# First loads of a fused attention and mixing kernel, laid out anew over two DMA queues

## The edit

The K and Q weights go out first on ScalarE's queue. The first context goes out in two transfers on SyncE's queue, columns 0 to 511 and the rest, with a semaphore for each; unit kq00 waits for the first, kq01 for the second. The broadcast rows (512 KB as written) and the second context (768 KB), which ScalarE issued at the start, are issued by it after its part of unit kq01.

```diff
+        hT_first = sem("hT_first")
...
         def _(sp):
-            sp.dma_start(hTs[0][:], hT[0].rearrange("(c p) n -> p c n", p=P)).then_inc(hT_in[0], 16)
-            sp.dma_start(Wkq[:], w_kq).then_inc(w_in["kq"], 16)
+            first = hT[0].rearrange("(c p) n -> p c n", p=P)
+            sp.dma_start(hTs[0][:, :, 0:512], first[:, :, 0:512]).then_inc(hT_first, 16)
+            sp.dma_start(hTs[0][:, :, 512:NK], first[:, :, 512:NK]).then_inc(hT_in[0], 16)
             sp.dma_start(masks, mask[0]).then_inc(w_in["mask"], 16)
             sp.dma_start(Wvo[:], w_vo).then_inc(w_in["vo"], 16)
...
-                        if c == 0 and piece == 0:
+                        if b == 0 and c == 0 and piece == 0:
+                            pe.wait_ge(hT_first, 16)
+                        elif c == 0 and piece == (1 if b == 0 else 0):
                             pe.wait_ge(hT_in[b % 2], 16 * (b // 2 + 1))
...
         def _(act):
             act_fn = nc.scalar.activation
+            act.dma_start(Wkq[:], w_kq).then_inc(w_in["kq"], 16)
             act.dma_start(COL[:], cols).then_inc(w_in["cols"], 16)
             for dst, src in ((ident, ident_in), (bsum, bsum_in), (bfull, bfull_in)):
                 act.dma_start(dst[:], src).then_inc(w_in["const"], 16)
-            act.dma_start(ROW[:, :, :].rearrange("p r n -> p (r n)"), rows.to_broadcast([P, len(ROWS) * E]))\
-                .then_inc(w_in["const"], 16)
-            act.dma_start(hTs[1][:], hT[1].rearrange("(c p) n -> p c n", p=P)).then_inc(hT_in[1], 16)
...
                     last.then_inc(kq_hi, 1)
+                    if b == 0 and name == "kq01":
+                        act.dma_start(ROW[:, :, :].rearrange("p r n -> p (r n)"), rows.to_broadcast([P, len(ROWS) * E]))\
+                           .then_inc(w_in["const"], 16)
+                        act.dma_start(hTs[1][:], hT[1].rearrange("(c p) n -> p c n", p=P)).then_inc(hT_in[1], 16)
```

## What the kernel has to compute

```python
h = jnp.concatenate([x, latents], axis=1)          # 512 context rows, 256 tokens
q = (latents @ q_w + q_b).reshape(b, k_len, NH, DH)
kv = (h @ kv_w + kv_b).reshape(b, p + k_len, NH, DH, 2)
kmat, v = (kv[..., 0], kv[..., 1])
attn = jnp.einsum('bkhd,bnhd->bhkn', q, kmat) / DH
attn = jax.nn.softmax(jnp.where(full_mask, attn, -jnp.inf), axis=-1)
attn_out = jnp.einsum('bhkn,bnhd->bkhd', attn, v).reshape(b, k_len, H)
attn_out = attn_out @ out_w + out_b + residual     # then norm, MLP, second block
```

## The kernel as it stood

| | |
|---|---|
| time, median of 3 | 506.12 us (504.78 to 506.13) |
| span of the profiled execution | 501.5 us |
| PE, DVE, ACT, POOL busy | 86%, 65%, 43%, 21% of the span |
| first K matmul | 6.96 us |
| first issue of a spill | 13.01 us |
| first matmul of sequence 1's K | 21.43 us |
| first max matmul (pMX) | 31.06 us |
| DVE busy, 31 to 40 us | 8.04 of 9.00 us |

### Its profile

How to read it: one execution, slowest core, us unless ns; L and a number is a source line. 1 busy time by engine, 2 the same in 40 slices (tenths; PEclk the granted TensorE clock), 3 DMA queues, 4 the chain that set the end, 5 groups by cost and what they waited for, 6 DMA issues and landing times.

```text
span 501.5 us, 7172 instructions
## 1 busy us (share of the span) xinstructions
PE 432.1 (86%) x2676; PEld 262.7 (52%) x2676; DVE 324.4 (65%) x623; ACT 215.4 (43%) x417; POOL 104.7 (21%) x103
## 2 busy tenths in 40 slices
PE   4968999989988989999989999989999895964756
PEld 2722534446854544578536536845462683653534
DVE  1278676556368678865796984478975643588652
ACT  1431456665552546561625574365358231210221
POOL 8332001122100041411004142100435010023110
PEclk9985999999999989999999999999899995897797
DMA  7899916743502722200252230005210000000000
GB/s 270 273 320 291 345 48 179 222 127 127 175 16 64 182 73 63 65 3 0 65 136 55 65 107 2 0 1 128 62 42 2 1 0 1 0 0 1 1 21 21
DMA packets 24137, 44.56 MB, mean 89 GB/s; under 512 B 2436, under 2 KB 18468, under 8 KB 22952
## 3 DMA queue, kind: packets, MB, share of 16 engines
q1 hardware_dynamic: 23112, 42.58, 29.3%
q10 hardware_dynamic: 992, 1.54, 0.9%
HBM read 29.53 MB, written 14.42 MB: 88 GB/s over the span
## 4 chain that ended last, share of the span: by engine, by line
PE 65%; DVE 20%; ACT 7%; issue 3%; DMA 3%; SPq 1%; POOL 1%; ACTq 0%; DVEq 0%; POOLq 0%
PE pW L432 12%; PE pO L490 8%; DVE mx L979 8%; PE pST L473 7%; PE pMX L459 7%; PE pW L586 6%; PE pW L577 5%; ACT probs L711 4%; PE pW L515 4%; PE pW L528 3%; DVE A L936 2%; PE pW L500 2%; PE pW L440 2%; PE pW L655 1%; DVE A L963 1%
## 5 line engine op out<-in xcount | busy, mean ns | idle before, releaser
L979 DVE TENSOR_REDUCE mx<-pMX 128x1 f32<-128x512 f32 (+1 forms) x192 | 122.7, 685 | 43.9 <-PE pMX L459 43.0
L711 ACT ACTIVATE probs<-pST 128x512 f32<-128x512 f32 x192 | 104.2, 595 | 53.5 <-PE pST L473 51.0
L459 PE MATMUL pMX<-Kst,Qst 97*128 97x512 bf16 (+1 forms) x256 | 69.3, 349 | 15.6 <-DVE mx L979 12.5
L473 PE MATMUL pST<-Qst,Kst 99*128 99x256 bf16 x384 | 64.6, 279 | 3.6 <-ACT probs L711 1.6
L490 PE MATMUL pO<-probs,Vn 128*32 128x256 f32 x768 | 62.6, 398 | 0.3 <-ACT probs L711 0.3
L473 PEld LDWEIGHTS pST<-Qst,Kst 99*128 99x128 bf16 x384 | 29.9, 99 | 43.3 <-ACT probs L711 25.9
L459 PEld LDWEIGHTS pMX<-Kst,Qst 97*128 97x128 bf16 x256 | 20.9, 99 | 55.1 <-DVE mx L979 39.4
L936 DVE TENSOR_TENSOR_SCAN A<-four,COL,A 128x256 f32<-128x256 f32 x64 | 46.7, 791 | 0.3
L515 PE MATMUL pW<-hT,Wkq 128*128 128x256 f32 (+1 forms) x96 | 30.2, 467 | 7.0 <-DMA Wkq<-w_kq 7.0
L843 POOL TENSOR_TENSOR A<-A 128x1024 bf16<-128x1024 f32 x8 | 17.0, 2129 | 72.0 <-ACT A L725 72.0
L577 PE MATMUL pW<-T,Wup 128*128 128x256 f32 x128 | 29.1, 381 | 0.1
(11 more groups left out here) (139 smaller groups left out, 599.8 us busy)
## 6 DMA issues: line engine op xcount, KB each, us to landing
Kst<-k_stack SPq DMA_DIRECT2D x16, 576.0 KB
A<-v_rows SPq DMA_DIRECT2D x6, 1024.0 KB, 9.2
k_stack<-A SPq DMA_DIRECT2D x8, 576.0 KB, 3.1
k_stack<-A SPq DMA_DIRECT2D x8, 384.0 KB, 2.8
Qst<-q_stack SPq DMA_DIRECT2D x16, 192.0 KB
hT<-hT SPq DMA_DIRECT2D x3, 768.0 KB, 4.7
q_stack<-A SPq DMA_DIRECT2D x16, 128.0 KB, 3.1
Wsq<-w_sq SPq DMA_DIRECT2D x1, 2048.0 KB, 13.6
```

The lines of the kernel that those rows point to most:

```text
L459: last = mm(pMX[n % 2][:, at:at + hi - lo], Qst[s][0:R_MASK + 1, h, qt * P:(qt + 1) * P], Kst[s][0:R_MASK + 1, h, lo:hi], start=True, stop ...
L473: last = mm(pST[n % ST_BANKS][:, i, :], Kst[s][0:R_LO + 1, h, nt * P:(nt + 1) * P], Qst[s][0:R_LO + 1, h, :], start=True, stop=True)
L711: act_fn(probs[n % UNITS_P][:], pST[n % ST_BANKS][:], ACT.Exp, scale=1.0 / DH)\
L979: v.tensor_reduce(dst, src, AX.X, ALU.max).then_inc(max_done, 1)
```

## Timing with the edit

New time over old: 1.006, so slower.

| | before | after |
|---|---|---|
| time, median | 505.05 us (503.37 to 506.13) | 507.65 us (505.49 to 512.14) |
| span of the profiled execution | 501.5 us | 504.2 us |
| first K matmul | 6.96 us | 6.28 us |
| first spill issued / landed | 13.01 / 16.0 us | 12.31 / 19.8 us |
| last spill issued / landed | 22.11 / 24.64 us | 22.52 / 27.36 us |

Each column has eleven runs; the 506.12 us given ahead of the change was the median of three of those of the kernel before. The change makes the kernel slower: the ratio is 1.006, 95% interval 1.0033 to 1.0088, some 3 us. The profiled executions differ by 2.7 us, and at 42 us they are already 2.8 us apart; behind that point the distance stays.

What follows compares the result with a forecast made beforehand. The first stack, landing at 31.01 us, and the spills before it were taken to end the preamble. Gains of 1.7 plus 1.5 us against 3.4 us came near nothing; 0.2 us gain was expected: 505.9 us, range 504.2 to 507.4.

Steps and rivals of the forecast that it cites:

- The first product would start 1.7 us earlier: At the kernel's start: the first product no longer waits for 0.7 MB it does not need, 1.8 us at 382 GB/s.
- The two late loads are about 3.4 us of DMA work: Rows and second context, 1.31 MB, move into the busy DMA stretch from 15 us on and cost about 3.4 us there.
- earlier spills: Writes ahead of the first stack: the first spills follow the earlier first product, a gain of 1.7 us.
- The idle time between 10.4 and 15.2 us would be half filled: DMA ahead of the busy stretch: the later issue fills about half of 2.6 us idle time, counted as 1.5 us.
- The last spills may be bound by their issue: Last spills before the first stack: if issue binds them, up to 1.7 us is gained, 504.4 us; faster had 0.27.
- the stack's shift passes to the end almost whole: First stack, landing between 1 us earlier and 1 us later: its shift reaches the end, as maxima follow on VectorE.
- The strongest way to the other side: Spills and second context share bandwidth; last spill and stack 1 us or more later, second K unit held; 507.2 us, slower 0.20.

## Afterwards

### Why the prediction was wrong

It forecast 505.9 us, near no change, with 0.53 for that, and put a slower kernel at 0.20; measured was 507.65 us against 505.05 us, outside its range. The main cause of the loss: the broadcast rows and the second context (1.31 MB), issued at 11.46 and 11.83 us, kept the DMA engines until about 19 us, ahead of the spills, the writes of K and Q to DRAM that the next step waits for (first issued at 12.31 us). So the first spill took 7.5 us to land instead of 3.0 us, and all spills had landed 2.7 us later (27.36 instead of 24.64 us). With the two loads put back to the start the kernel took 505.35 us, with the two loads issued only 1.6 us earlier 504.18 us, and with nothing changed but their late issue 510.83 us. With the two loads issued behind the first spills, but still ahead of the later ones, it took 507.86 us: it is the last spill that counts.

- **The first product would start 1.7 us earlier, at 5.2 us.** It started 0.68 us earlier, at 6.28 us. The estimate took it that only the 1.05 MB it needs would be moved by then. The DMA view up to 6.15 us shows 1.41 MB: parts of the transfers issued behind (the rest of the context, the V weights, constants) came through beside them. The mechanism was right, the term was over twice too large. The Trainium skill (DMA: Bandwidth & Descriptors, section "Issuing engines are not separate DMA queues") says that a second issuing engine only saves issue time. That agrees: the weights' issue moved from 1.23 to 0.73 us, and by 6.15 us 1.41 MB had moved in the kernel before as in the kernel after.
- **The two late loads are about 3.4 us of DMA work, against which stand 3.2 us of earlier spills and filled idle time.** This is the step that failed, in all its terms. The work was sized at the 382 GB/s of a stretch of plain loads; in fact 0.98 MB moved in the 4.7 us from 12.3 us on, at 208 GB/s, and the last packets of the loads moved between 18.5 and 19 us, some 6 us after the first. The earlier spills were worth 0.7 us (first issue at 12.31 instead of 13.01 us), not 1.7 us. What remained, 3.4 us more from the end of the K and Q units to the last landing, less these 0.7 us, is the 2.7 us measured. The sum was also slack in itself: half of 2.6 us of idle time is 1.3 us and not 1.5 us, and 1.7 plus 1.5 less 3.4 is a loss of 0.2 us, which was then put down as a gain of 0.2 us.
- **Only bytes against bandwidth were counted, not which transfer is served first.** The engines worked off the loads first. From 12.3 to 17 us nothing of the spills moved; with the loads issued behind the first spills it was the other way round, and the first spill landed in 4.0 us.
- **The idle time between 10.4 and 15.2 us would be half filled.** It was not filled: the engines were 43% busy there (45% before) and moved 107 GB/s (167 before). And the prediction looked at idle time that could be filled and not at idle time made: between 7.0 and 10.4 us the rate fell from 382 to 98 GB/s, as little was out. That work came back later, where the engines are full.
- **The last spills may be bound by their issue, and the stack's shift passes to the end almost whole.** The second half held in its number only. The first max matmul, which waits for the stack, came 2.0 us later (33.09 instead of 31.06 us), the first maxima were complete 2.8 us later, and the end came 2.7 us later. The rest was added by another path: ScalarE, and behind it TensorE, waited for the spills, and the last unit of sequence 1 ran into the maxima. The first half did not hold. The spills' issues did not even come earlier: the last went out at 22.52 us instead of 22.11 us, since the last nine issues took 6.6 us instead of 5.2 us of SyncE's time.
- **The strongest way to the other side: the last spill lands over 1 us later, 507.2 us, and the second context holds up the second K unit.** That is what happened but for the last part; this way had been given 0.20. The context was there when TensorE came to it at 20.74 us. It was the last of the four K and Q units of sequence 1 that was held up, by 3.0 us, because ScalarE may not overwrite the split parts before all spills have landed.

The evidence for the opposite outcome was in the profile of the kernel before: from 15 us on the engines were 92 and 101% busy, and the spills are the chain. Whatever is moved into such a stretch needs a reason why it is not paid in full; two half-sized reasons were set against an undersized cost.

### What to carry to other kernels

Before a load is issued later, look at where the DMA engines are idle before and after it: here the two loads cost nothing at the start, and taking them away there only left the engines empty. What counts is which transfer of the chain is issued next behind it; a bulk load that goes out just ahead of the chain's transfers can hold them up even from another queue (the first spill took 7.5 us to land instead of 3.0 us). The chain may swallow the first part of such a delay, so two loads that alone held up the last spill by nothing and by 1.0 us held it up by 3.4 us together: test them together, and move the issue by a unit before giving the idea up (1.6 us earlier took the whole loss away).

### What the runs showed of the hardware, unexpectedly

- **Two queues, served nearly in order of issue.** 0.98 MB of ScalarE's queue and no packet of SyncE's in 12.3 to 17 us, with spills issued since 12.31 us, which by the kernel before would move from about 13.2 us on. Loads issued at 13.18 us, behind the first spills, did not move a packet before 15 us. Only the order was shown, not what makes it; nor is it shown whether loads as such come before spills once both wait (in that run they held the engines for 78% against 22% from 15 to 20 us).
- **Loads run slowly there.** 208 GB/s at 75% busy engines, where the kernel before moved the same two loads at some 370 GB/s between 8 and 10 us, with the engines full. The rows late by themselves landed 4.1 us after their issue, the context late by itself 5.0 us. Why the loads are so slow while spills are being issued stays open.
- **TensorE's clock falls at another moment in each execution.** With the change it fell to 0.50 (1.2 GHz) between 29 and 30 us, soon after a stop of 3.0 us; with the late issue alone a like stop was followed by 1.00 up to 35 us; in the kernel before, with a stop of 2.6 us, it fell between 33 and 34 us. The last unit's eight matmuls took 3.23 us at the lower clock and 1.99 us at the higher. So part of the distance between two single profiles is the clock.
- **TensorE's slow start scatters.** In all eight traces the first matmuls run at half the later pace: an instruction of 512 columns takes 0.85 us, and later 0.43 us, a factor of two as between the clock's two levels of 1.2 and 2.4 GHz, although the column of the granted clock reads 1.00 there. The engine had done nothing before. The switch comes at another moment in each execution. The twelve matmuls of the first two units took 3.45 us later in the kernel before; at the start they took 5.15 us before and 5.14 us after, but from 5.41 to 6.49 us in six variants of the kernel. That is over 1 us between executions of like code. In the kernel with the new first loads and the late loads back at the start they took 6.16 us, which ate the 0.78 us of its earlier first product. The Trainium skill (TensorE: Matmul & The Clock Gate, section "Part 1: The HAM clock gate (the "warmup" mystery)") calls the start at the low clock variable from run to run; the traces agree, with these numbers.
